# Clearing two DRAM row tables: from the edge stage of layers 0 and 1 to the sort stage

### What does this kernel compute?

```python
# layer 0: sum over dst
edge_feat = mish(x[src] + edge_attr_16 @ We + b)
aggr = segment_sum(edge_feat, dst)
# layer 1: statistics of the edge attributes over src
seg_sum, seg_max = segment_sum(edge_attr_32, src), segment_max(edge_attr_32, src)
# layer 2: attention, softmax over dst
q, k, v = h @ Wq + bq, h @ Wk + bk, h @ Wv + bv
alpha = sum(q[dst] * (k[src] + edge_attr_32 @ We)) / sqrt(64)
# layer 3: messages, summed over src
e = silu(concat([h[src], h[dst], edge_weight1]) @ eW1 + eb1)
e = silu(e @ eW2 + eb2)
agg = segment_sum(e, src)
```

### Which lines change?

Both tables were cleared in `edges01`: each unit wrote 1024 rows of each table, 512 KB, from a zero tile of 128 x 1024 floats. Now `sort_by_source` does it: each chunk writes 512 rows of each table, 256 KB, from a zero tile of 128 x 512 floats, with a lag of three turns. The bytes in all are the same. SyncE issues the clears in both kernels, and waits for all of them at the end of the stage.

```diff
@@ sort_by_source
+                zero = sb("r_zero", [P, CH], F32, ctx)
+                zeroed, cleared = sem("r_zeroed"), sem("r_cleared")
...
-                        pipeline(sp, [(fetch, 0)])
+
+                        def clear(ch):
+                            for table in (q_rows, a_rows):
+                                sp.dma_start(table[bass.ds(ch.n * CH, CH), :].rearrange("(p t) f -> p (t f)", p=P),
+                                             zero[:, :]).then_inc(cleared, 16)
+                        sp.wait_ge(zeroed, 1)
+                        pipeline(sp, [(fetch, 0), (clear, 3)])
+                        sp.wait_ge(cleared, 2 * CHUNKS * 16)
                         sp.wait_ge(marked, 16 * BLOCKS)
...
+                        dve.memset(zero[:, :], 0.0).then_inc(zeroed, 1)
@@ edges01
-                zero = sb("e0_zero", [P, EP // UNITS], F32, ctx)
-                zeroed, cleared, early_moved = sem("e0_zeroed"), sem("e0_cleared"), sem("e0_early")
+                zeroed, early_moved = sem("e0_zeroed"), sem("e0_early")
...
-                        dve.memset(zero[:, :], 0.0).then_inc(zeroed, 1)
                         dve.memset(we[:, :], 0.0).then_inc(zeroed, 1)
-                        dve.wait_ge(zeroed, 2)
+                        dve.wait_ge(zeroed, 1)
...
-                        def clear(un):
-                            for table in (q_rows, a_rows):
-                                sp.dma_start(table[bass.ds(un.n * (EP // UNITS), EP // UNITS), :].rearrange("(p t) f -> p (t f)", p=P),
-                                             zero[:, :]).then_inc(cleared, 16)
-                        pipeline(sp, [(fetch, 0), (fetch_keep0, 2), (clear, 2)], UNITS, RING)
-                        sp.wait_ge(cleared, 2 * UNITS * 16)
+                        pipeline(sp, [(fetch, 0), (fetch_keep0, 2)], UNITS, RING)
```

### What does the profiler show before the change?

One profiled execution on the slowest core, in us unless ns is written; L12 is line 12 of the kernel. 1 busy time (PEld: TensorE's weight loads), 2 busy tenths in 40 slices (PEclk: granted clock), 3 DMA queues, 4 the chain that ended last, 5 costly groups with the idle time before them and its releaser, 6 DMA issues. The chain is left out here.

```text
span 5291.9 us, 84068 instructions
## 1 busy us (share of the span) xinstructions
PE 3290.7 (62%) x16492; PEld 2123.3 (40%) x16492; DVE 3736.0 (71%) x8132; ACT 1974.1 (37%) x4393; POOL 3621.2 (68%) x3613
## 2 busy tenths in 40 slices
PE   3355555553555555543788888988864566666665
PEld 2354554543333333322345444544533333333333
DVE  8566666664555555545499999999973577777773
ACT  8211111111444444431255555555541344444442
POOL 6677777776777777740577777777751777777773
PEclk9999999999755555555699999999985789899896
DMA  1233333333676776730466666666640555555551
GB/s 45 50 76 75 76 76 75 76 74 72 220 230 224 227 227 223 228 98 3 136 186 189 188 188 188 188 189 186 186 131 18 149 178 175 176 177 175 176 177 54
DMA packets 707460, 765.03 MB, mean 145 GB/s; under 512 B 259480, under 2 KB 539160, under 8 KB 707416
## 3 DMA queue, kind: packets, MB, share of 16 engines
q1 hardware_dynamic: 417496, 396.15, 25.9%
q0 software_dynamic: 121952, 207.85, 14.4%
q10 hardware_dynamic: 167968, 160.55, 8.8%
HBM read 474.65 MB, written 289.52 MB: 144 GB/s over the span
## 5 line engine op out<-in xcount | busy, mean ns | idle before, releaser
L1177 POOL DMA_INDIRECT e_kv<-kv_tab,e_idx x808 | 901.8, 1116 | 370.1 <-issue 195.6
L550 POOL DMA_INDIRECT rec_s<-r_rec,r_place_i x808 | 824.3, 1020 | 247.5 <-issue 221.0
L1372 POOL DMA_INDIRECT e_bg<-b_tab,e_idx x808 | 804.9, 996 | 255.6 <-issue 231.6
L942 POOL DMA_INDIRECT e_x<-in_x,e_idx x707 | 735.1, 1040 | 237.1 <-issue 205.4
L512 PE MATMUL r_got<-r_seen,r_hot_t 128*128 128x25 f32 x1616 | 379.6, 388 | 451.8 <-issue 323.5
L512 PEld LDWEIGHTS r_got<-r_seen,r_hot_t 128*128 128x128 f32 x1616 | 359.9, 328 | 467.9 <-issue 326.4
L454 DVE SCALAR_TENSOR_TENSOR r_junk<-r_row,key,consts 128x128 bf16<-128x128 int32 x808 | 238.0, 350 | 347.4 <-DMA r_row<-in_src_flat 347.4
L1455 DVE SCALAR_TENSOR_TENSOR e_bg<-e_wd,weight_s,e_bg 128x128 f32<-128x128 f32 x808 | 231.1, 348 | 245.5 <-DMA e_bg<-b_tab,e_idx 245.4
L531 ACT CAST r_hot_t<-r_flip 128x512 f32<-128x512 bf16 x202 | 118.2, 585 | 736.6 <-PE r_flip L497 736.6
L1098 DVE TENSOR_SCALAR e_cap<-e_y 128x512 f32<-128x512 f32 x101 | 47.0, 465 | 461.1 <-ACT e_y L1066 456.8
L1412 PE MATMUL e_z<-e_h,e_w 128*128 128x512 f32 x404 | 267.1, 748 | 159.1 <-ACT e_h L1432 159.1
(11 more groups left out here) (328 smaller groups left out, 8927.3 us busy)
## 6 DMA issues: line engine op xcount, KB each, us to landing
run<-e_rows ACTq DMA_DIRECT2D x404, 256.0 KB
run<-e_rows ACTq DMA_DIRECT2D x202, 260.0 KB
r_row<-in_src_flat SPq DMA_DIRECT2D x202, 256.0 KB
q_rows<-e_zero SPq DMA_DIRECT2D x101, 512.0 KB
a_rows<-e_zero SPq DMA_DIRECT2D x101, 512.0 KB
e_qg<-q_rows SPq DMA_DIRECT2D x202, 256.0 KB
e_ag<-a_rows SPq DMA_DIRECT2D x202, 256.0 KB, 3.9
e_keep<-keep_d SPq DMA_DIRECT2D x303, 128.0 KB
```

What stands on the lines that cost most here:

```text
L550: pool.indirect_dma_start(rec_s, bass.IndirectOffsetOnAxis(place_i[:, ch.s, t:t + 1], 0), rec[:, ch.s, t, :], None).then_inc(sent[ch.s], 16)
L942: pool.indirect_dma_start(sent_x[:, un.s, q, h, :], None, a["x"], bass.IndirectOffsetOnAxis(idx[:, un.s, h, q:q + 1], 0)).then_inc(got[un. ...
L1177: pool.indirect_dma_start(kv_g[:, ch.s, t, :], None, kv_tab, bass.IndirectOffsetOnAxis(idx[:, ch.s, t:t + 1], 0)).then_inc(got[ch.s], 16)
L1372: pool.indirect_dma_start(b_g[:, ch.s, t, :], None, b_tab, bass.IndirectOffsetOnAxis(idx[:, ch.s, t:t + 1], 0)).then_inc(got[ch.s], 16)
```

### How long did it take before?

| what | value |
|---|---|
| median of 3 runs | 5314.73 us (5296.79 to 5318.75) |
| the profiled execution's own time | 5293.85 us |
| its span | 5291.9 us |
| busy share PE / DVE / ACT / POOL | 62% / 71% / 37% / 68% |
| HBM read / written | 474.65 MB / 289.52 MB |

### What happened to the run time?

Run time went up by 1.6%.

| | median | lowest to highest |
|---|---|---|
| before | 5307.3 us (4 runs) | 5296.79 to 5318.75 |
| after | 5392.59 us (4 runs) | 5381.16 to 5406.94 |

The ratio is 1.0162, with a 95% interval of 1.0125 to 1.0198: slower by 85 us. The profiled execution took 5406.94 us, the longest of the four, with a span of 5405.1 us.

A forecast was written before the change was run, and what follows sets the result against it. GpSimd's scatters set the pace, but the clears push the three-chunk row-fetch loop past it: +91 us, less up to 10 in the edge stage, plus perhaps 5 for slower scatters, makes +86 us, 5400 us (5305 to 5500).

The forecast's parts named there:

- the loop: Sort stage: scatters land, record fetch, row fetch, places, scatters three chunks later; some 14.4 us against GpSimd's 15.7.
- The slack: Sort stage: the three-chunk loop could grow 1.3 us before exceeding GpSimd's time.
- the transfer term: Sort stage: 512 KB of clears ahead of the row fetch on the same queue could cost 1.5 to 3.2 us.
- the gain of the edge stage: Edge stage, which the clears leave: gives back little, at most about 10 us, as SyncE never holds a gather back.
- the slower scatters: Sort stage: scatters themselves becoming slower, perhaps 5 us in all.
- 2.7 us of growth: Sort stage: the loop lengthens by 2.7 us to 17.1, 0.45 us per chunk over today, +91 us over 202 chunks.
- SyncE's 1 us for two more DMAs: Sort stage: issuing two clears between record fetch and next row fetch costs SyncE about 1 us.
- the prediction's way to the other side: Clears hide in the sort stage's slack and edge-stage gathers shorten, 35 us, giving 5280 us; faster was given 0.13.

### Why the kernel became slower, and where the prediction was right and wrong

The prediction was 5400 us (5305 to 5500); 5392.59 were measured, 85 us over the kernel before. The direction, the stage and the loop were right. The slack, the transfer term, the gain of the edge stage and the slower scatters were mis-sized, and their errors largely cancelled: that the forecast came within 8 us is in good part luck.

**The main cause.** In the sort stage GpSimd scatters four tiles per chunk, and a loop runs beside it: the scatters of a chunk must land, then SyncE fetches the record for that buffer and after it the next row; VectorE, in its program order, compares with that row before it writes the places that GpSimd scatters to three chunks later. The clears, two DMAs of 256 KB per chunk, made this loop longer than GpSimd's own time, 17.47 us for three chunks against 15.91. The scatters, from first to last, took 1170.8 us against 1070.6. With the same clears in the same stage, but the row fetched one chunk earlier, they took 1066.9 us and the kernel 5284.73. That edit alone, with the clears in their old place, gave 5308.98 us and 1067.3 us of scatters. So the loss of the sort stage comes whole through this loop.

**Which loop, and that it would bind: right.** It was read from one chunk of the timeline and from VectorE's 293.9 us of waiting for rows, which looked harmless as GpSimd was the bottleneck.

**The slack of 1.3 us: mis-sized.** The prediction had the loop at 14.4 us against GpSimd's 15.7 (15.91 measured). It took the next scatter after the places as the scatter that needed them. It was another chunk's; their own came 2.73 us after the places in that chunk, 2.84 on average. Less the 0.93 us that stay where GpSimd does wait, the slack was 1.9 us. With 1.9 us in place of 1.3 the sum's 2.7 us of growth would have given (2.7 - 1.9) / 3 x 202 = 54 us in place of 91. Nor was it a hard edge: with one table cleared in this stage the three steps from the scatters' end to the use of the row grew by 2.29 us together, and 61 us were lost, more than the excess over 1.9 us alone makes (0.39 / 3 x 202 = 26 us). The landing times scatter (standard deviation 0.57 us in the changed kernel, 0.19 before), so some chunks wait while others have slack left, and a chunk of four scatters takes 0.19 us longer, its first scatter above all (1.24 us on average against 0.96).

**SyncE's 1 us for two more DMAs: right.** The gap from record to row fetch grew from 0.85 to 1.91 us. But it was not needed for most of the loss: with the clears behind the row fetch the gap was 0.88 us and the kernel still took 5370.75; with the clears on ScalarE's queue it was 0.83 us and the kernel took 5393.29.

**The clears ahead of the row in the queue, 1.5 to 3.2 us: wrong in place.** No row of the trace gave this price, and the row was used only 0.32 us later after its fetch. The larger term was one that the prediction did not have: the small scatters before the record fetch land later, 2.94 us after GpSimd is done with them against 1.48. About 1.05 of these 1.46 us pass before the scatter's own last data packet starts (1.83 us after GpSimd is done against 0.78), which fits a wait for a turn on the DMA engines.

Two things put large transfers ahead of the scatter. One is the clears' own bytes. The other is the row fetch, itself 256 KB: issued 1.06 us later, it stands less than 2 us ahead of the last scatter's end in 123 of 175 chunks, where it did in 3. With an eighth of the clears' bytes but as many DMAs the landing already grew by 0.93 us, and at equal distance from the row fetch the full clears add 0.35 to 0.5 us to that kernel's landing (2.05 against 1.70 us at 2 to 3 us). Another queue did not help, as with the clears on ScalarE's the landing took 3.54 us. The Trainium skill states in "DMA: Bandwidth & Descriptors", section "Queues, rings and completion order", that a DMA engine's semaphore increment lands only after every earlier write from that engine, across its queues. This rule could be behind part of the 0.4 us that are lost after the scatter's last data packet has started; no run here shows that.

The growth from the scatters' end to the use of the row was 2.84 us against the forecast 2.7, but made up of other parts, and that is luck.

**Slower scatters, 5 us: too small as booked, and not a cause of its own.** The scatters' busy time grew by 25.4 us and GpSimd's idle time by 74.8, together the 100.2 us of the stage. With the row fetched early and all the traffic in place, the mean of a scatter fell from 1052 back to 1017 ns: the longer scatters go with the waits.

**The edge stage, at most 10 us given back: too small.** The gathers themselves gave nothing back: 951.3 us against 949.4, though the DMA share fell from 0.69 to 0.54. So the prediction's way to the other side, shorter gathers, did not come about; its 35 us also priced a fall from 1044 to 944 ns at 0.05 us for each of 707 gathers, where the difference is 0.10. But the prediction asked only whether SyncE held a gather back. Before, it had waited 21.1 us for VectorE in the whole stage and hardly for anything else, so it was behind, with 3.18 us for the first clear of each unit alone, and was still issuing 29 us after the last gather. Without them the stage ends about 20.5 us sooner, and the stretch to the next gather is 20.9 us shorter. This is the gain of the move, and it shows in the total once the row is fetched early: 5284.73 us with the clears moved and 5308.98 without, which is 24.2 and 5.8 us under the runs of the kernel before that were taken beside each. The clears need not all leave for it: with seven eighths of their bytes still in the edge stage SyncE waited 81.2 us for VectorE, was done 4 us before the last gather, and the same stretch took 295.6 us against 318.3.

**The sum.** 100.2 us in the sort stage less 20.9 at the end of the edge stage is 79 us; the medians differ by 85. The other stretches of the profiled pair, layer 3's gathers left out, add the missing 6 us in pieces of at most 4.3, which this document does not explain.

**Left open.** That the row fetch's nearness delays the landing is read from the traces, chunk by chunk; no run moved the row fetch alone. Nor was it tried to let VectorE write the places before it compares the row.

### What carries over to other kernels?

Before moving DMA work into a stage whose engines look free on average, find each loop that goes through a DMA's landing, follow one item around it by its own number (not to the next instruction of the same kind), and compare it with the bottleneck's time over as many items; a DMA share of 0.34 says nothing about how late a small transfer lands behind a burst, and the burst can be a fetch of the loop itself (here 256 KB) that now comes closer. Where such a loop is close, asking for its input one step earlier can cost nothing (here a fetch split in two and reordered, 5393 to 5285 us) and is worth doing together with the move. And an engine that issues DMAs and never waits is behind: look for its cost at the end of the stage, not in the waits of the bottleneck.

### What did the runs show of the hardware that I had not expected?

- GpSimd's small scatters landed late behind large transfers of another queue, though the DMA engines are busy only 0.57 of the time in the sorting loop of the changed kernel: 3.24 us after GpSimd is done against 1.66 (early row fetch, with and without the clears). A fetch of 256 KB goes with it as the clears do: with only small clears the landing took 2.94 us when that fetch was issued less than 1 us before the scatter's end, and 1.41 us at 3 to 4 us.
- The size of a DMA alone did not set how long its issue held SyncE. Of two clears of 512 KB per unit in the edge stage the first took 3.18 us and the second 0.38 (medians of 101); with one of them per unit it took 0.54 us.
- The gathers of layer 3, the same code in all eight profiled executions, took 1049.9 to 1086.7 us from first to last, with a median of 944 ns for one gather in each and a mean of 996 to 1042 ns: a profiled pair can differ by 30 us there with no change in that stage.
